# Graph attention and an expert layer on one core: where the first expert's weight tiles are loaded and split

## The chip, the cores and the metric

The kernel runs on one NeuronCore of a Trainium2 chip. The metric is the device time of one execution in microseconds. An execution was also recorded by the hardware profiler; its timeline counts from the start of its span.

## The reference, cut to what matters

```python
# x: (625, 512); src, dst: 10000 edges
def gnn(nodes, edge_index, W, b_w, a, b_a):
    h = nodes @ W + b_w                                   # 512 x 512
    s_dst, s_src = h @ a[:512], h @ a[512:]
    e = leaky_relu(s_dst[dst] + s_src[src] + b_a, 0.2)
    w = exp(e)
    denom = segment_sum(w, dst, 625)
    return segment_sum((w / denom[dst])[:, None] * h[src], dst, 625)

def ffn(x, rw, rb, w1, b1, w2, b2):                       # 8 experts, hidden 2048
    leaf = leaf_probs(x, rw, rb)                          # 8 leaves of a depth 3 tree
    h = gelu(einsum('nd,edh->neh', x, w1) + b1, exact)
    y = einsum('neh,ehd->ned', h, w2) + b2
    return einsum('ned,ne->nd', y, leaf)

x = x + gnn(layernorm(x), edges, W, b_w, a, b_a)
x = x + ffn(layernorm(x), rw, rb, w1, b1, w2, b2)
```

## The kernel before, in words

The 625 nodes are five blocks of 125 (NB = 5, TB = 125). Products in float32 are done as three matmuls on split operands: `hi` is a rounded copy (ScalarE), `lo` is the rest, a subtraction (VectorE, in one case GpSimd), and a product is hi x hi, hi x lo and lo x hi (`product`).

The program is written engine by engine, so each engine's order is the order of its code; the engines meet at semaphores.

**Graph stage.** The edges become a 625 x 625 matrix of counts: for each of 20 steps of four edge columns VectorE (and ScalarE, in `far`) writes one-hot rows, `one_hot_step(i)`, and TensorE sums their products (`count_steps`). Only three steps' rows are held at a time. Steps 0 to 6 are the first group, 7 to 13 the second, 14 to 19 the third; behind each group the counts are unpacked. Between them the normalized input is transposed block by block (`transpose_block`), split into `xt_hi` and `xt_lo`, and multiplied by the graph weight (`hidden_graph`). `scores(b)` adds the bias and takes two dot products with the vector `a`. These vectors and the bias are loaded into `xn`, which holds the normalized input until its last transposition, so SyncE issues them when five transpositions are done. From the scores come `diag`, the exponentials, the attention weights and the aggregation (`attend`, TensorE).

**Second layernorm.** For each block VectorE adds the aggregated result and takes mean and variance, GpSimd computes `rstd` (a power) and `shift`, ScalarE normalizes (for the last block VectorE), TensorE transposes, ScalarE and VectorE split; ScalarE also keeps an unsplit copy, `xt_raw`.

**Expert stage.** w1 comes in tiles of 256 hidden columns through two buffers `w1_raw`, w2 in tiles of 256 rows through two buffers `w2_raw`. The first tiles, six pieces of 128x512 (`FRONT_RAW`, FRONT_PIECES = 6), are split apart from the rest: the `hi` parts by ScalarE in `weight_hi`, the `lo` parts by GpSimd in `weight_lo`. Hidden tiles 0 and 1 of the first expert are computed plainly (`classic`), all others by a seven-product scheme (`strassen`) between output products (`output(e, q, t, b)`: t is one of two tiles of 128 hidden rows, b the block).

Before the change the graph weight is loaded into the two `w1_raw` buffers (line 108), so SyncE waits for `wg_ready` before it loads the first expert's tiles. ScalarE waits for these tiles ahead of `h_hi_part(0)` (lines 473 to 477). TensorE's last ten output products go block by block, both t of a block together (lines 1359 to 1361); t=1 of block 0 waits for `h_ready`, written behind the last gelu.

## Time and profile before

| | us |
|---|---|
| median of 3 runs | 971.29 (971.11 to 973.39) |
| profiled execution | 972.09 |
| its span | 970.2 |
| TensorE matmul busy | 949.4 (98%) |
| VectorE busy | 709.1 (73%) |
| ScalarE busy | 494.5 (51%) |
| GpSimd busy | 14.2 (1%) |

Read it so: the busy share of TensorE is a mean over stages; in the expert loop it is nearly full, in the first 130 us it has pauses. The mean granted clock of TensorE is 0.996 of full. What counts for a change is which wait ends last in the stretch that it touches, so the rows below are from the first 125 us and the last 15.

### The profile page before, as it was taken

Reading aid. Unit: us, or ns where it says so; the run is one execution under the profiler, and the core shown is the slowest. Engines: PE = TensorE matmul, PEld = TensorE weight load, DVE = VectorE, ACT = ScalarE, POOL = GpSimd, SP = SyncE. Lnnn points to the kernel's source line nnn. Section 1 sums busy time; section 2 is a strip of 40 time slices with the busy share of each in tenths; the row PEclk is TensorE's granted clock in tenths of the full one; section 3 lists DMA queues with packets and bytes.
Section 4 is the critical chain, followed back from the end, with each engine's and each line's share of the span. In section 5 each row is a group of like instructions: output and inputs, shape, how many; then the busy total and the mean of one; then the engine's idle time right before and its main releaser. Section 6 shows DMA issues by size and latency. Waiting matters only on the chain.

```text
span 970.2 us, 14981 instructions
## 1 busy us (share of the span) xinstructions
PE 949.4 (98%) x5293; PEld 847.9 (87%) x5293; DVE 709.1 (73%) x1350; ACT 494.5 (51%) x825; POOL 14.2 (1%) x30
## 2 busy tenths in 40 slices
PE   9888899999999999999999999999999999999997
PEld 8787698888888888888888888888888888888886
DVE  8899765777777776777677767777677777786764
ACT  7463364455555545545554554555455545555551
POOL 1000400000000000000000000000000000000000
PEclk9999999999999999999999999999999999999999
DMA  4400036222222232232222222222223222222201
GB/s 100 122 1 1 1 85 154 86 87 87 88 75 78 67 85 86 86 86 74 77 68 83 86 86 86 83 68 70 81 86 86 86 83 68 74 78 86 86 22 54
DMA packets 54782, 74.06 MB, mean 76 GB/s; under 512 B 3212, under 2 KB 36108, under 8 KB 54629
## 3 DMA queue, kind: packets, MB, share of 16 engines
q1 hardware_dynamic: 54754, 73.70, 25.8%
q8 instruction: 15, 0.25, 0.1%
q14 instruction: 13, 0.11, 0.0%
HBM read 72.41 MB, written 1.28 MB: 76 GB/s over the span
## 4 chain that ended last, share of the span: by engine, by line
PE 85%; DVE 9%; DMA 3%; POOL 1%; ACT 1%; issue 1%; SPq 0%; DVEq 0%; ACTq 0%
PE y_ps L1072 15%; PE y_ps L1073 15%; PE y_ps L1074 15%; PE r_ps L1072 13%; PE r_ps L1074 13%; PE r_ps L1073 13%; DMA w_raw<-in_w 2%; DVE oh_src L675 2%; DVE oh_dst L679 2%; POOL wb_lo L366 1%; DVE count L730 0%; DVE ex_sl L708 0%; DVE hg_lo L720 0%; DVE s_lo L923 0%; DVE stats L759 0%
## 5 line engine op out<-in xcount | busy, mean ns | idle before, releaser
L1072 PE MATMUL y_ps<-w_hi,h_hi 128*125 128x512 f32 x640 | 252.4, 394 | 1.6 <-DVE h_lo L929 1.6
L1073 PE MATMUL y_ps<-w_lo,h_hi 128*125 128x512 f32 x640 | 252.1, 394 | 0.0
L1074 PE MATMUL y_ps<-w_hi,h_lo 128*125 128x512 f32 x640 | 251.7, 393 | 0.0
L929 DVE TENSOR_TENSOR h_lo<-g,h_hi 128x314 fp32r<-128x314 f32 (+1 forms) x192 | 114.1, 595 | 143.6 <-ACT h_hi L530 143.6
L1074 PEld LDWEIGHTS y_ps<-w_hi,h_lo 128*125 128x125 f32 x640 | 118.8, 186 | 29.6
L1072 PEld LDWEIGHTS y_ps<-w_hi,h_hi 128*125 128x125 f32 x640 | 119.1, 186 | 11.3 <-DVE h_lo L929 2.1
L1073 PEld LDWEIGHTS y_ps<-w_lo,h_hi 128*125 128x125 f32 x640 | 118.8, 186 | 9.1
L1072 PE MATMUL r_ps<-s_hi,wt_hi 128*128 128x314 f32 x372 | 114.7, 308 | 0.9 <-DVE u L1007 0.9
L1074 PE MATMUL r_ps<-s_hi,wt_lo 128*128 128x314 f32 x372 | 115.2, 310 | 0.0
L1073 PE MATMUL r_ps<-s_lo,wt_hi 128*128 128x314 f32 x372 | 114.1, 307 | 0.0
L530 ACT ACTIVATE h_hi<-g 128x314 fp32r<-128x314 f32 (+1 forms) x192 | 106.5, 555 | 6.9
L563 ACT ACTIVATE wt_hi<-t_raw 128x1024 fp32r<-128x1024 f32 x62 | 65.8, 1061 | 86.1 <-DVE t_raw L952 86.1
L626 ACT ACTIVATE g<-z,b_now 128x314 f32<-128x314 f32 x62 | 34.6, 558 | 146.0 <-DVE z L1029 146.0
L551 ACT ACTIVATE g<-z_b,b_now 128x628 f32<-128x628 f32 x62 | 51.0, 822 | 77.6 <-DVE z_b L1039 77.6
L1072 PE MATMUL r_ps<-xt_hi,wb_hi 128*128 128x314 f32 x280 | 87.3, 312 | 0.3 <-issue 0.3
L1074 PE MATMUL r_ps<-xt_hi,wb_lo 128*128 128x314 f32 x280 | 86.5, 309 | 0.0
L1073 PE MATMUL r_ps<-xt_lo,wb_hi 128*128 128x314 f32 x280 | 86.2, 308 | 0.0
L1072 PEld LDWEIGHTS r_ps<-s_hi,wt_hi 128*128 128x128 f32 x372 | 70.3, 189 | 9.9 <-DVE u L1007 1.3
L970 DVE TENSOR_TENSOR w_lo<-w_raw,w_hi 128x1024 fp32r<-128x1024 f32 x63 | 77.2, 1225 | 0.6
L1073 PEld LDWEIGHTS r_ps<-s_lo,wt_hi 128*128 128x128 f32 x372 | 70.6, 190 | 8.0
L965 DVE TENSOR_TENSOR wt_lo<-t_raw,wt_hi 128x1024 fp32r<-128x1024 f32 x62 | 75.6, 1219 | 0.0
L1074 PEld LDWEIGHTS r_ps<-s_hi,wt_lo 128*128 128x128 f32 x372 | 70.1, 188 | 0.0
(160 smaller groups left out, 1550.6 us busy)
## 6 DMA issues: line engine op xcount, KB each, us to landing
w_raw<-in_w SPq DMA_DIRECT2D x128, 512.0 KB, 3.7
b_all<-in_b SPq DMA_DIRECT2D x1, 1920.0 KB
acc<-in_x SPq DMA_DIRECT2D x1, 1200.0 KB
out_x<-acc SPq DMA_DIRECT2D x5, 240.0 KB
w_raw<-in_w_gnn SPq DMA_DIRECT2D x1, 1024.0 KB, 11.8
xn<-in_a_vec SPq DMA_DIRECT2D x2, 240.0 KB
xn<-in_b_w SPq DMA_DIRECT2D x1, 240.0 KB
b_all<-in_b SPq DMA_DIRECT2D x1, 80.0 KB
```

What stands on the lines that cost most here:

```text
L530: act.activation(h_hi[q % 2][:, tile, cols], g[:, tile, cols], ACT.Copy).then_inc(h_hi_ready, 1)
L551: act.activation(g[:, 1, :], z_b[:], ACT.Gelu, bias=b1_now[:, 2 * q + 1:2 * q + 2]).then_inc(gelu_done, 1)
L563: act.activation(wt_hi[s][:], t_raw[:], ACT.Copy).then_inc(w1_hi_ready, 1)
L626: act.activation(g[:, 0, HW:NT], z21[:], ACT.Gelu, bias=b1_now[:, 2 * q:2 * q + 1]).then_inc(gelu_done, 1)
L675: one_hot = dve.tensor_scalar(oh_src[:, s, :], iota_src[:], edge_f[:, 0, col], None, ALU.is_equal)
L679: dve.tensor_scalar(oh_dst[:, s, :], iota_src[:, 0:OW], dst_lo[:, col], dst_val[:, col], ALU.is_equal, ALU.mult).then_inc(oh_ready, 1)
L929: dve.tensor_tensor(h_lo[q % 2][:, tile, cols], g[:, tile, cols], h_hi[q % 2][:, tile, cols].bitcast(F32), ALU.subtract).then_inc(h_ready, 1)
L965: dve.tensor_tensor(wt_lo[s][:], t_raw[:], wt_hi[s][:].bitcast(F32), ALU.subtract).then_inc(w1_ready, 1)
L970: dve.tensor_tensor(w2_lo[s][:], w2_raw[:, s, :, :], w2_hi[s][:].bitcast(F32), ALU.subtract).then_inc(w2_ready, 1)
L1072: pe.matmul(out_ap, lhs[0], rhs[0], start=start, stop=False, skip_group_check=onto)
L1073: pe.matmul(out_ap, lhs[0], rhs[1], start=False, stop=False, skip_group_check=onto)
L1074: return pe.matmul(out_ap, lhs[1], rhs[0], start=False, stop=stop, skip_group_check=onto)
```

## The change

The graph weight is loaded into the first 512 columns of each row of `xt_raw` instead of `w1_raw`. So SyncE loads the first w1 tiles and the first w2 tile right behind it, and the vectors after that, when the transpositions are done. ScalarE makes the six `hi` pieces in one go, behind `far(9)`, and VectorE the six `lo` pieces behind `one_hot_step(9)`; GpSimd's `weight_lo` is gone. VectorE's wait for the vectors stands behind these subtractions. `one_hot_step(8)` goes behind the first three `transposed_lo`. The last ten output products are reordered.

```diff
-            wg_raw = w1_raw[:].rearrange("p s k n -> p (s k n)").rearrange("p (k n) -> p k n", k=DK)
+            wg_raw = xt_raw[:, :, 0:D]
...
+            load_w1(0, 0)
+            load_w1(0, 1)
+            load_w2(0, 0)
             sp.wait_ge(tp_done, NB)
...
             sp.dma_start(ba_bc[:], b_a.partition_broadcast(TB)).then_inc(vec_in, 16)
-            sp.wait_ge(wg_ready, DK)
-            load_w1(0, 0)
-            load_w1(0, 1)
-            load_w2(0, 0)
             load_w2(0, 1)
...
-            def weight_lo(*pieces):
-                for m in pieces:
-                    pool.wait_ge(front_hi_ready, m + 1)
-                    pool.tensor_tensor(FRONT_LO[m], FRONT_RAW[m], FRONT_HI[m].bitcast(F32),
-                                       ALU.subtract).then_inc(front_ready, 1)
...
-                if b < 3:
-                    weight_lo(2 * b, 2 * b + 1)
...
-            far(9, 10)
+            far(9)
             for s in range(2):
                 act.wait_ge(w1_in[s], 16)
             act.wait_ge(w2_in[0], 16)
+            weight_hi(0, 1, 2, 3, 4, 5)
+            far(10)
             for b in range(NB):
                 h_hi_part(b)
-                if 1 <= b <= 3:
-                    weight_hi(2 * b - 2, 2 * b - 1)
...
-            graph_weight_lo(0)
-            graph_weight_lo(1)
-            one_hot_step(8)
-            graph_weight_lo(2)
-            graph_weight_lo(3)
+            for k in range(DK):
+                graph_weight_lo(k)
             for b in range(3):
                 transposed_lo(b)
+            one_hot_step(8)
             unpack(0)
             transposed_lo(3)
             transposed_lo(4)
+            one_hot_step(9)
+            for m in range(FRONT_PIECES):
+                dve.wait_ge(front_hi_ready, m + 1)
+                dve.tensor_tensor(FRONT_LO[m], FRONT_RAW[m], FRONT_HI[m].bitcast(F32),
+                                  ALU.subtract).then_inc(front_ready, 1)
             dve.wait_ge(vec_in, 112)
-            one_hot_step(9)
...
-            for b in range(NB):
-                for t in range(2):
-                    output(E - 1, QP - 1, t, b)
+            for t, b in ((0, 0), (0, 1), (0, 2), (0, 3), (1, 0), (0, 4), (1, 1), (1, 2), (1, 3), (1, 4)):
+                output(E - 1, QP - 1, t, b)
```

VectorE, around one-hot steps 8 and 9, before (`oh_src`, `oh_dst` are one-hot rows, `count` the unpacking, the first row that writes `xn` opens the scores of block 0):

```order
L715 TENSOR_TENSOR wg_lo<-w_raw,wg_hi 128x512 [waits wg_hi_ready] x2
L675 TENSOR_SCALAR oh_src<-iota_src,edge_f 125x626 [waits oh_used]
...
L715 TENSOR_TENSOR wg_lo<-w_raw,wg_hi 128x512 [waits wg_hi_ready] x2
L664 TENSOR_TENSOR xt_lo<-r_ps,xt_hi 128x4x125 [waits xt_hi_ready] x3
L686 TENSOR_SCALAR count<-packed 125x314 [waits packed_ready] x5
L692 TENSOR_SCALAR count<-packed 125x314 [waits dn_ready] x5
L664 TENSOR_TENSOR xt_lo<-r_ps,xt_hi 128x4x125 [waits xt_hi_ready] x2
L675 TENSOR_SCALAR oh_src<-iota_src,edge_f 125x626 [waits oh_used,vec_in]
...
L705 TENSOR_TENSOR xn<-r_ps,xn 125x512 [waits hg_done]
```

The same place on VectorE after (line numbers are those of the changed kernel):

```order
L705 TENSOR_TENSOR wg_lo<-xt_raw,wg_hi 128x512 [waits wg_hi_ready] x4
L654 TENSOR_TENSOR xt_lo<-r_ps,xt_hi 128x4x125 [waits xt_hi_ready] x3
L665 TENSOR_SCALAR oh_src<-iota_src,edge_f 125x626 [waits oh_used]
...
L676 TENSOR_SCALAR count<-packed 125x314 [waits packed_ready] x5
L682 TENSOR_SCALAR count<-packed 125x314 [waits dn_ready] x5
L654 TENSOR_TENSOR xt_lo<-r_ps,xt_hi 128x4x125 [waits xt_hi_ready] x2
L665 TENSOR_SCALAR oh_src<-iota_src,edge_f 125x626 [waits oh_used]
...
L773 TENSOR_TENSOR wb_lo<-w_raw,wb_hi 128x512 [waits front_hi_ready] x4
L773 TENSOR_TENSOR w_lo<-w_raw,w_hi 128x512 [waits front_hi_ready] x2
L695 TENSOR_TENSOR xn<-r_ps,xn 125x512 [waits hg_done,vec_in]
```

One-hot step 8 has moved behind the first three `xt_lo`, six subtractions stand ahead of the scores, and the wait for the vectors (`vec_in`) has moved from one-hot step 9 to the scores.

TensorE, the last ten output products, before (one product is three rows; each h_ready names one more part of the hidden tile):

```order
L1072 MATMUL y_ps<-w_hi,h_hi 125x512 [waits h_ready,w2_ready]
L1073 MATMUL y_ps<-w_lo,h_hi 125x512
L1074 MATMUL y_ps<-w_hi,h_lo 125x512
L1072 MATMUL y_ps<-w_hi,h_hi 125x512 [waits h_ready]
L1073 MATMUL y_ps<-w_lo,h_hi 125x512
```

and after:

```order
L1064 MATMUL y_ps<-w_hi,h_hi 125x512 [waits h_ready,w2_ready]
L1065 MATMUL y_ps<-w_lo,h_hi 125x512
L1066 MATMUL y_ps<-w_hi,h_lo 125x512
L1064 MATMUL y_ps<-w_hi,h_hi 125x512
L1065 MATMUL y_ps<-w_lo,h_hi 125x512
```

The second product no longer waits for a further part; the wait for the t=1 tile now stands at the fifth product.

## Rows read from the trace of the kernel before

**Rows 1.** VectorE timeline, start to 44 us; columns: start, length, engine, line, operation, tiles, shapes, count.
```profile
12.07 1.28 DVE L759 BATCH_NORM_STATS2 stats<-acc 125x6 f32<-125x512 f32 x2
...
27.22 1.29 DVE L715 TENSOR_TENSOR wg_lo<-w_raw,wg_hi 128x512 fp32r<-128x512 f32 x2
28.42 1.85 DVE L664 TENSOR_TENSOR xt_lo<-r_ps,xt_hi 128x500 fp32r<-128x500 f32 x3
...
37.36 0.39 DVE L675 TENSOR_SCALAR oh_src<-iota_src,edge_f 125x626 f16<-125x626 f16 x1 [3.60 <-DMA ba_bc<-in_b_a]
...
43.74 0.69 DVE L720 TENSOR_TENSOR hg_lo<-xn,hg_hi 125x512 fp32r<-125x512 f32 x1
```
**Rows 2.** TensorE timeline, graph stage; in brackets the idle time before and what ended it.
```profile
29.15 1.23 PE L1080 MATMUL r_ps<-ident,xn 125*128 125x125 f32 x8 [2.50 <-DVE xt_lo L664]
...
61.33 1.33 PE L1154 MATMUL r_ps<-ex_sl,ones_f 125*125 125x125 f32 x10 [0.45 <-DVE ex_sl L790]
```
**Rows 3.** SyncE timeline: the issue of the first vector.
```profile
30.42 0.35 SPq L294 DMA_DIRECT2D xn<-in_b_w  x1
```
**Rows 4.** ScalarE timeline, 43 to 47 us.
```profile
43.08 0.63 ACT L446 ACTIVATE hg_hi<-xn 125x512 fp32r<-125x512 f32 x1 [5.65 <-DMA w_raw<-in_w]
...
45.61 1.13 ACT L442 ACTIVATE wb_hi<-w_raw 128x512 fp32r<-128x512 f32 x2
```
**Rows 5.** Stretches of 1 us: length, then PE, PEld, DVE, ACT, POOL, clock, DMA share, GB/s.
```profile
13.00:14.00 1.00, 1.00 (x10) 1.00 (x9) 1.00 (x4) 0.97 (x3) 0.00 (x0) 1.00 0.04 16
...
38.00:39.00 1.00, 1.00 (x7) 0.77 (x6) 1.00 (x5) 0.00 (x0) 0.00 (x0) 1.00 1.09 363
```
**Rows 6.** GpSimd timeline, second layernorm.
```profile
107.60 2.55 POOL L366 TENSOR_TENSOR wb_lo<-w_raw,wb_hi 128x512 fp32r<-128x512 f32 x2
110.09 0.55 POOL L372 TENSOR_TENSOR rstd<-var_eps,minus_half 125x1 f32<-125x1 f32 x1
```
**Rows 7.** ScalarE timeline, second layernorm.
```profile
110.95 0.81 ACT L384 ACTIVATE xn<-acc,shift,rstd 125x512 f32<-125x512 f32 x1 [2.45 <-POOL shift L376]
...
117.43 0.81 ACT L384 ACTIVATE xn<-acc,shift,rstd 125x512 f32<-125x512 f32 x1 [1.03 <-POOL shift L376]
118.15 1.52 ACT L400 ACTIVATE xt_raw<-r_ps 128x500 f32<-128x500 f32 x3
```
**Rows 8.** TensorE timeline, second layernorm.
```profile
111.81 0.65 PE L1080 MATMUL r_ps<-ident,xn 125*128 125x125 f32 x4 [0.56 <-ACT xn L384]
...
115.15 0.62 PE L1080 MATMUL r_ps<-ident,xn 125*128 125x125 f32 x4 [0.59 <-ACT xn L384]
...
118.82 0.62 PE L1080 MATMUL r_ps<-ident,xn 125*128 125x125 f32 x4 [1.66 <-ACT xt_raw L400]
119.77 0.57 PE L1072 MATMUL r_ps<-xt_hi,wb_hi 128*128 128x314 f32 x1 [0.33 <-issue]
...
123.01 0.70 PE L1080 MATMUL r_ps<-ident,xn 125*128 125x125 f32 x4
```
**Rows 9.** VectorE timeline, end of the second layernorm.
```profile
117.20 0.75 DVE L850 SCALAR_TENSOR_TENSOR acc<-y_ps,rden,acc 125x512 f32<-125x512 f32 x1
...
120.78 0.54 DVE L884 TENSOR_SCALAR xn<-acc,moments,rstd 125x512 f32<-125x512 f32 x1
```
**Rows 10.** Stretches with the granted clock (third number from the right).
```profile
26.70:29.10 2.40, 0.00 (x0) 0.00 (x0) 2.40 (x7) 0.45 (x2) 0.00 (x0) 1.00 0.00 0
...
120.40:123.00 2.60, 2.60 (x11) 2.58 (x11) 0.92 (x2) 0.00 (x0) 0.00 (x0) 0.50 0.00 0
```
**Rows 11.** TensorE timeline, the last output products.
```profile
957.28 0.40 PE L1072 MATMUL y_ps<-w_hi,h_hi 128*125 128x512 f32 x1
...
959.77 0.50 PE L1072 MATMUL y_ps<-w_hi,h_hi 128*125 128x512 f32 x1 [1.63 <-DVE h_lo L929]
```
**Rows 12.** A stretch of 1 us during the stores, columns as in rows 5.
```profile
964.00:965.00 1.00, 1.00 (x6) 0.78 (x6) 0.39 (x1) 0.00 (x0) 0.00 (x0) 1.00 0.77 209
```
**Rows 13.** SyncE timeline: the last block's large store.
```profile
967.18 0.33 SPq L338 DMA_DIRECT2D out_x<-acc  x1
```

## The prediction

> **What bounds the kernel now.** I read the page's busy shares first: TensorE is busy nearly all the time, and in the steady expert loop nothing around the change alters its work, so a gain can only come from stretches in which TensorE waits on the path to the end. I then read the four engines' timelines over the first 160 us, the SyncE queue and the stretches with granted clock, and last the final 15 us. Three places matter.
>
> First, the graph stage. VectorE runs without a pause from 4 us, except at 37.36, where it has stood 3.60 us for the last of the small vectors [rows 1]. TensorE's own pause at 29.15 (2.50 us, for `xt_lo`) is followed by uninterrupted work until it waits for VectorE's `diag` at 61.33 [rows 2]. The reader is to see that VectorE, not TensorE, carries this stage. The vectors are issued at 30.42 [rows 3], so they land 37.36 - 30.42 = 6.9 us later. ScalarE stands 5.65 us for the first expert's tiles and so makes `hg_hi` late, at 43.08; its own two copies of such tiles take 1.13 us [rows 4].
>
> Second, the second layernorm. GpSimd's six subtractions stand in its queue between the small powers that give `rstd` and `shift`: two take 2.55 us, so the second `rstd` starts at 110.09 and not behind the first [rows 6]. ScalarE's normalizations therefore start 3.2 us apart, the second at 110.95 and the fourth at 117.43, and the copies `xt_raw` follow it [rows 7]. TensorE waits 0.56, 0.59 and 1.66 us for its transpositions [rows 8].
>
> Third, the end: TensorE does one product at 957.28 and stands 1.63 us until `h_lo` of the second tile is there, since the order asks for t=1 of block 0 second [rows 11].
>
> **Graph stage, step by step.** (1) The reordering near 25 us puts three `xt_lo` ahead of one-hot step 8. Two `wg_lo` take 28.42 - 27.22 = 1.20 us, 0.60 each [rows 1]. The first `xt_lo` moves ahead by one one-hot step, so the 2.50 us pause of TensorE shrinks to about 0.3 and the projections start 2.2 us earlier. I count this as nothing: VectorE had no pause there, does the same work in another order, and everything TensorE waits for later comes from VectorE. The 2.2 us come back as a longer wait ahead of the `diag` products (0.45 becomes about 2.7).
>
> (2) The wait for the vectors moves from ahead of one-hot step 9 to ahead of the scores, and six subtractions of 128x512 stand before it. They are of the shape of `wg_lo`: 6 x 0.60 = 3.60 us, which fills exactly the 3.60 us of pause. VectorE reaches the scores at 39.27 instead of 39.35. Are its inputs there? ScalarE is through its two `xt_hi` and the one-hot at about 30.0, needs six copies of about 0.53 us, and ends near 33.3; VectorE wants the first at 35.7. The vectors are issued at about 28.2 and land by 35.1, wanted at 39.3: 4 us of slack. Behind the new wait on VectorE stand the scores, and behind these everything; so this slack matters most. (3) `hg_hi` of block 0 no longer waits for a transfer; `hg_lo`, which began 0.20 us late at 43.74 [rows 1, 4], loses that. The sum for this stage is 0.08 + 0.20 = 0.3 us. Bounds: if the subtractions take 0.69 each (their busy length), 0.3 - 0.5 = -0.2; at GpSimd's 1.28 each it would be -3.8, but that is another engine, so I take the value of the nearest row, 0.60.
>
> (4) The transfers. Three loads of 0.5 MB are issued at 3 us, right behind x and the graph weight, which now lies in `xt_raw`. Before, all early traffic is over by 13 us [rows 5]; at the 363 GB/s shown for expert tiles at 38 us the 1.6 MB take 4.4 us more, so they are there before 20, wanted at 30. Even at a third of that rate they would be in time. SyncE gains nothing else, being idle. VectorE starts its statistics at 12.07 with no pause [rows 1], so x was already there although the graph weight was in flight behind it.
>
> **Second layernorm.** Without the subtractions `shift` of each block follows its variance by about 0.9 us. Normalization 1 moves from 110.95 to about 109.5, the one of block 2 from about 114.2 to 111.9 (now behind ScalarE's own `xt_hi`), and block 3's from 117.43 to 114.8. What is late next is TensorE's own aggregation of the last block plus ScalarE's copies. TensorE loses the waits of 0.56 and 0.59 and the restarts behind them, 1.5 us in all: VectorE can pick up the last block at 115.65 and not at 117.20 [rows 9]. `xt_raw` runs from 115.5 to 117.0 (before 118.15 to 119.67), and the first expert product starts at 117.1 instead of 119.77: 2.65 us. These twelve products run at half clock before: the granted clock is 0.50 from 120.40 to 123.00 [rows 10], which is the 1.2 GHz level; they take 123.01 - 119.77 = 3.24 us [rows 8]. At twice the clock they take half of that, 1.6, and a little for what does not scale; I take 1.8, so 1.4 us more can go. Before the fall TensorE had stood 1.66 us and done only four transpositions; now it stands about 0.55 and 0.45 us around the transposition of block 3. It also stood 2.40 us at 26.70 and kept the clock at 1.00 [rows 10], so I expect full clock. Then `xn` of block 4 must be there: by the 1.5 us GpSimd's power for it ends at 118.2 and `xn` moves from 120.78 to 118.3, done by 118.85 [rows 9]. The products end at 118.9. The last transposition moves from 123.01 to 118.95: 4.05 us. Router, table load and the first gelus follow rigidly, as does the chain over `s_lo` to the bias load and the expert tiles. Range: 2.65 (clock stays low) to 4.05.
>
> The Trainium skill, "TensorE: Matmul & The Clock Gate", section "Part 1: The HAM clock gate", states that the throttled state is the default and that activity releases it. By that page alone the remaining pauses could leave these products at 1.2 GHz; the sum would then take 2.65 and not 4.05 for this stage. The trace agrees that both levels occur and so leaves this a rival, below.
>
> **The end.** The new order has four products of t=0 first (957.28 to 960.06), while `h_lo` was there for the product of 959.77. The pause goes: of the ten products, three matmuls or 0.70 us each, nine stood from 959.77 on and now stand from 957.98 on, and the slower restart (0.50 us) goes too: 1.9 us. Price of the order: blocks 1 to 4 now end 0.7 us apart and not 1.4; VectorE's add takes 0.75 busy and SyncE's pair of stores about 0.7, so both just keep up. The stores are 0.25 MB each. The DMA engines show 209 GB/s at a share of 0.77 [rows 12], so some 270 at most: 0.93 us per block, four blocks 3.7 us from 963.65, ending at 967.4. Before, the last store was issued at 967.18 [rows 13] and would now be issued at 965.3, ending near 967.3. I take off 0.2: 1.7 us. Bounds: 0 (the stores end as before) and 1.9.
>
> **Sum.** 0.3 + 4.0 + 1.7 = 6.0 us. The profiled execution took 972.09 (span 970.2), so 966.1; the median of the runs is 0.8 lower, so 965.3.
>
> **Rivals.** (A) The clock stays at 1.2 GHz in the first expert products. For it: the pauses around them do not vanish, and the fall came here before. Against: the waits ahead shrink from 2.8 to about 1.0 us. Gain 6.0 - 1.4 = 4.6, so 966.7. The same could happen behind the longer wait for `diag`; VectorE is busy with other work for most of the time that twenty slower counts would add (2.6 us), so I put it at 0.4 at most.
> (B) The end gives nothing: the stores are bound by the DMA engines, whose traffic starts at the same time as before because block 0 ends at the same time. For it: in the middle of the stores the rate is 209 GB/s [rows 12], and 1.25 MB at that rate take 6.0 us, nearly the whole time from block 0's store to the end. Against: the share of 0.77 leaves room. Gain 4.3, so 967.0.
> (C) Slower: the three early loads share the DMA engines evenly with x. Place: VectorE's wait for x at 12.07, ahead of everything. The first 2.4 MB are through in the ten microseconds to 13 [rows 5], 240 GB/s. If five loads shared that evenly, x with its 1.25 MB would be among the last of 3.9 MB, near 20 us: a pause of 8 us less the 6.0 gained gives 973.3. It decides from the point at which x lands over 6 us after 12.07. Against: x was in by 12.07 while the graph weight still flew, which an even sharing would not give. The Trainium skill, "DMA: Bandwidth & Descriptors", section "Two DMAs through the same engine are not ordered", says that descriptors of one queue start in order but are pipelined; by its pipelining x could be a little late, and the trace's undelayed statistics speak for little.
> (D) The change does not do what it says: the expert tiles or vectors come late, and VectorE stands in front of the subtractions or the scores. Each microsecond there is lost at once; with 2 us it is 967.3.
>
> **How the numbers follow.** Forecast 0.66, with a range of its own of 964.4 to 966.2; (A) 0.13; (B) 0.10; (C) 0.04; (D) 0.04; what is left, 0.03, is a mixture near no change. (A) with (B) gives 968.4. The range for 8 in 10 is 964.0 to 967.6. This kernel tells about 0.3% (2.9 us) from no change. Faster: forecast, (A), (B) and most of (D): 0.93. Same 0.03, slower 0.04.
>
> **What would show it.** VectorE: no pause near 34 to 39, subtractions of 0.60, scores near 39.3; a pause ahead of them is (D). TensorE: about 2.7 us of wait before the `diag` products. GpSimd: powers directly behind each variance. The granted clock at 117 to 119: 1.00, or 0.50 for (A). The last transposition about 4.3 us earlier than 123.01. At the end, no pause behind 958 on the old scale and the last store 1.9 us earlier by itself, with the traffic ending at once; a longer traffic tail is (B). Statistics later than 12.07 are (C). The prediction is wrong if the gain up to 130 us is under 3 us, or if the end moves by under 1 us.

## The result and the profile after

| | before | after |
|---|---|---|
| median (lowest to highest) | 972.36 (971.11 to 973.40), 6 runs | 968.05 (965.78 to 968.78), 6 runs |
| ratio, 95% interval | | 0.9953 [0.9938, 0.9967] |
| profiled execution, span | 972.09, 970.2 | 968.60, 966.8 |

The change gains 4.3 us where I had forecast 6.0, and 968.05 lies above my range of 964.0 to 967.6. (The range counts from 971.3, the median of the three runs that I had; six runs of the kernel before have 972.36.) The six times of after do not form one cloud: two lie at 965.8 and four at 967.8 to 968.8.

**The graph stage** went as worked out. VectorE's timeline of the changed kernel (start, duration, engine, line, operation, count):

```profile
35.71 2.48 DVE L773 TENSOR_TENSOR wb_lo<-w_raw,wb_hi 128x512 fp32r<-128x512 f32 x4
38.12 1.28 DVE L773 TENSOR_TENSOR w_lo<-w_raw,w_hi 128x512 fp32r<-128x512 f32 x2
39.32 0.67 DVE L695 TENSOR_TENSOR xn<-r_ps,xn 125x512 f32<-125x512 f32 x1
...
43.49 0.69 DVE L710 TENSOR_TENSOR hg_lo<-xn,hg_hi 125x512 fp32r<-125x512 f32 x1
```

No wait for the vectors is left, the six subtractions take 3.6 us, the scores open at 39.32 (forecast 39.27), and `hg_lo` starts 0.25 us earlier than 43.74 [rows 1]. TensorE waits 2.41 us ahead of its `diag` products (forecast 2.7).

**The second layernorm** gained 1.0 us at its end, not 2.65. GpSimd does what I expected, one power behind each variance, where [rows 6] had subtractions between them:

```profile
106.98 0.54 POOL L364 TENSOR_TENSOR rstd<-var_eps,minus_half 125x1 f32<-125x1 f32 x1 [87.94 <-DVE var_eps L848]
...
108.83 0.54 POOL L364 TENSOR_TENSOR rstd<-var_eps,minus_half 125x1 f32<-125x1 f32 x1 [1.04 <-DVE var_eps L848]
...
110.68 0.54 POOL L364 TENSOR_TENSOR rstd<-var_eps,minus_half 125x1 f32<-125x1 f32 x1 [1.04 <-DVE var_eps L848]
```

But TensorE, which answers to [rows 8], ran the aggregation of the blocks at 1.2 GHz just there. Its timeline, and then the stretches (length, busy time and count of TensorE, weight loads, VectorE, ScalarE and GpSimd, granted clock, share of the DMA engines, GB/s):

```profile
107.55 0.39 PE L1162 MATMUL y_ps<-hg_lo,attn_hi 125*125 125x512 f32 x1
...
108.46 0.63 PE L1162 MATMUL y_ps<-hg_lo,attn_hi 125*125 125x512 f32 x1
108.89 0.63 PE L1164 MATMUL y_ps<-hg_hi,attn_lo 125*125 125x512 f32 x1
...
118.77 0.38 PE L1064 MATMUL r_ps<-xt_hi,wb_hi 128*128 128x314 f32 x1 [0.33 <-issue]
```

```profile
107.00:108.00 1.00, 1.00 (x7) 0.87 (x7) 0.97 (x2) 0.18 (x1) 0.71 (x2) 0.99 0.02 8
108.00:109.00 1.00, 1.00 (x4) 0.77 (x3) 0.93 (x5) 0.64 (x1) 0.17 (x1) 0.50 0.00 0
...
120.00:122.00 2.00, 2.00 (x17) 2.00 (x16) 0.58 (x2) 0.78 (x2) 0.00 (x0) 1.00 0.00 0
```

A matmul of 512 columns starts 0.43 us behind the last one in place of 0.23, and the reader sees the cause in the granted clock, the third figure from the right in the second stretch: 0.50. The fall that [rows 10] had at 120 us is gone, as forecast; another one stands 12 us earlier. The first expert product starts at 118.77, where I had 117.1 and before had 119.77. The last transposition starts at 120.59 (123.01 before, forecast 118.95).

**The end.** TensorE has no pause any more: its last ten products start 2.90 us earlier (954.38 against 957.28 [rows 11]; 2.42 of it were there at the last transposition, and no row shown here explains the other 0.5) and SyncE's last issue comes 4.62 us earlier. The span ends only 3.4 us earlier. SyncE's last issues, and what it waited for:

```profile
962.56 0.33 SPq L337 DMA_DIRECT2D out_x<-acc  x1
962.93 0.47 SPq L338 DMA_DIRECT2D out_x<-acc  x1
```

```profile
SPq L66 <- DMA out_x<-acc: 3.0, 1, 3.0
```

In the kernel before, the last issue starts at 967.55 and the same wait takes:

```profile
SPq L66 <- DMA out_x<-acc: 1.9, 1, 1.9
```

The DMA engines are full where [rows 12] had a share of 0.77:

```profile
962.00:963.00 1.00, 0.00 (x0) 0.00 (x0) 0.35 (x1) 0.00 (x0) 0.00 (x0) 1.00 1.04 330
963.00:964.00 1.00, 0.00 (x0) 0.00 (x0) 0.00 (x0) 0.00 (x0) 0.00 (x0) 1.00 0.85 279
```

So three questions: is the fall of the clock at 108 us part of the change or chance; what is the new order at the end worth; and what does each half of the front's edit give. The kernel before was timed beside each group of runs; its 76 executions have a median of 971.6 (969.5 to 973.9). Differences below are of medians, and ratios are to the kernel before of the same group. The groups are e2 to e5, e6 to e9, e10 to e13, e14 to e17, and e18 with e19; each ran on a chip of its own, and the kernel before has medians of 972.0, 971.6, 971.1, 970.9 and 971.9 in them. So a difference between runs of two groups is uncertain by about 1 us, and where it matters the gain on the group's own kernel before is given too.

### The profile page after: what moved, and what is told of

The parts are those of the page before. It is cut to its first block, busy times and chain, and to the rows that moved or that the text cites. A ratio compares the mean times of both kernels' runs of the same rounds, so it can differ in the third digit from the quotient of the medians.

```text
span 966.8 us, 14980 instructions
## 1 busy us (share of the span) xinstructions
PE 949.3 (98%) x5293; PEld 847.1 (88%) x5293; DVE 712.3 (74%) x1356; ACT 494.9 (51%) x825; POOL 6.9 (1%) x24
## 4 chain that ended last, share of the span: by engine, by line
PE 87%; DVE 8%; DMA 3%; ACT 1%; issue 1%; SPq 0%; DVEq 0%
PE y_ps L1064 15%; PE y_ps L1065 15%; PE y_ps L1066 15%; PE r_ps L1064 13%; PE r_ps L1066 13%; PE r_ps L1065 13%; DVE oh_src L665 2%; DMA w_raw<-in_w 1%; DVE oh_dst L669 1%; DMA acc<-in_x 1%; PE y_ps L1078 1%; DVE ex_sl L698 0%; DVE count L720 0%; PE y_ps L1161 0%; PE y_ps L1162 0%
## 5 line engine op out<-in xcount | busy, mean ns | idle before, releaser
L609 ACT ACTIVATE g<-r_ps,b_now 128x314 f32<-128x314 f32 x62 | 32.6, 525 | 73.7 <-PE r_ps L1066 73.7
```

Of the source, the lines that this page charges most:

```text
L609: act.activation(g[:, 0, 0:HW], r_ps[:, 0, 0:HW], ACT.Gelu, bias=b1_now[:, 2 * q:2 * q + 1]).then_inc(gelu_done, 1)
```

## Experiments on the clock

**e13_again**: the changed kernel once more.

> The changed kernel itself again, beside the three others on the same chip. By the theory that its clock falls by chance near 108 us, its times lie in two groups some 2 us apart around 965.8 and 968.3 again, wider than those of the kernels with mixed denominators, whose lowest and highest lie 1.2 to 1.4 us apart; rival: one group only, and the difference of the mixed ones (967.22 against 968.05) is no gain.

Measured 967.53 (965.53 to 969.51), ratio 0.9958 [0.9943, 0.9973]. Its profile has the fall at 107 us again. The twelve executions of the two series split by their mean granted clock: the five at 0.995 or 0.996 took 965.5 to 967.0 (mean 966.0), the seven at 0.992 to 0.994 took 967.8 to 969.5 (mean 968.5). The difference, 2.4 us, is more than the 1.56 us that the fall costs on the spot (11.79 us from GpSimd's first power to the first expert product in after, 10.23 in e5 below). Only two of the seven were profiled, and both show the fall; where the clock was low in the other five no trace shows. The pooled median of after is 967.9, a gain of 3.7 us on the pooled 971.6.

**e5_end_spaced**: its edit is at the end only, so its first 950 us are those of the changed kernel.

```diff
-(0, 0), (0, 1), (0, 2), (0, 3), (1, 0), (0, 4), (1, 1), (1, 2), (1, 3), (1, 4)
+(0, 0), (0, 1), (0, 2), (0, 3), (1, 0), (1, 1), (1, 2), (0, 4), (1, 3), (1, 4)
```

> The changed kernel with the wide products spread differently at the end: tile 1 of blocks 0, 1 and 2 stands ahead of tile 0 of block 4, so stores of blocks 0 and 1 leave about 0.7 us earlier and tile 1 of 2 one place earlier. Theory 1 (stores queue at the DMA engines): the earlier stores drain sooner, the last two land earlier, and the kernel is 0.3 to 0.7 us faster than the changed one. Rival (the time behind the last issue is a fixed cost of a store): the last issue is not moved and the time is the same within 0.1 us. Third: an accumulator or the cast of a block isn't ready for the products moved forward, and TensorE waits 0.3 us or more at the end.

Measured 967.91 (966.20 to 969.76), ratio 0.9962 [0.9950, 0.9974]: no faster than the changed kernel; the end is taken up below. Its profile is the witness for the clock. The same instructions in the same order, and the clock stays up here; a stretch, and GpSimd's and TensorE's timelines:

```profile
108.00:109.00 1.00, 1.00 (x6) 0.76 (x5) 0.97 (x4) 0.01 (x1) 0.73 (x2) 1.00 0.00 0
```

```profile
106.34 0.55 POOL L364 TENSOR_TENSOR rstd<-var_eps,minus_half 125x1 f32<-125x1 f32 x1 [87.54 <-DVE var_eps L848]
```

```profile
110.16 1.01 PE L1072 MATMUL r_ps<-ident,xn 125*128 125x125 f32 x8
...
116.57 0.39 PE L1064 MATMUL r_ps<-xt_hi,wb_hi 128*128 128x314 f32 x1 [0.34 <-issue]
```

GpSimd's first power is at 106.34 here, so the first expert product comes 10.23 us behind it. My prediction had 117.1 - 106.83 = 10.27; before it was 119.77 - 106.83 = 12.94. So the 2.65 us are real where the clock is granted, and the fall at 108 is not a property of the new order alone.

The two profiles differ earlier too. In after the clock is low once before this place, from 73.8 to 80.7 us; in e5 it is low twice, from 60.9 to 64.3 and from 74.5 to 77.9. The stretch from 78 to 80 us in after, then in e5:

```profile
78.00:80.00 2.00, 2.00 (x10) 1.73 (x9) 2.00 (x7) 1.15 (x2) 0.00 (x0) 0.50 0.00 0
```

```profile
78.00:80.00 2.00, 2.00 (x17) 2.00 (x16) 2.00 (x7) 0.93 (x2) 0.00 (x0) 1.00 0.00 0
```

GpSimd's first power comes 0.64 us earlier in e5 than in after, and with the 1.56 us behind it the first expert product comes 2.2 us earlier. At TensorE's last product 1.45 us of that are left (959.65 against 961.10).

**e4_den_mix**: the changed kernel with the row of twenty narrow products broken up.

```diff
-            for ib in (3, 4):
-                for jb in range(NB):
-                    m = denominator(ib, jb, r_ps[0:TB, 0, 2 * ib:2 * ib + 2])
-                m.then_inc(den_done, 1)
             pe.wait_ge(packed_ready, 3 * NB)
+            pairs = [(ib, jb) for ib in (3, 4) for jb in range(NB)]
             for jb in range(NB):
+                for ib, kb in pairs[2 * jb:2 * jb + 2]:
+                    d = denominator(ib, kb, r_ps[0:TB, 0, 2 * ib:2 * ib + 2])
+                    if kb == NB - 1:
+                        d.then_inc(den_done, 1)
                 m = attend(3, jb, (0, 1))
```

> The changed kernel, but the twenty two-column denominator products of blocks 3 and 4, which ran in a row at 103 to 105 us, stand in fours between the five wide aggregation products of block 3. Theory 1 (the clock falls at 108 because TensorE did little work in that row of narrow products): the granted clock stays at 1.00 from 108 to 111, the seven aggregation products behind take 0.40 and not 0.63 us each, the first expert product is 1 to 1.5 us earlier than 118.77, and the kernel gains 1 to 1.5 us on the changed one, about 966.8. Rival: the clock falls because of the pauses between 106 and 111, in which TensorE waits for GpSimd; then it falls here too and the time is that of the changed kernel within 0.3 us. Third: the denominators come up to 1 us later and hold the reciprocals of blocks 3 and 4, and the kernel loses up to 1 us.

Measured 967.22 (966.62 to 967.98), ratio 0.9950 [0.9936, 0.9963]; its five executions all have a mean clock of 0.996, and in its profile

```profile
108.00:109.00 1.00, 1.00 (x8) 0.91 (x7) 0.93 (x5) 0.53 (x1) 0.28 (x1) 1.00 0.00 0
```

```profile
117.10 0.38 PE L1064 MATMUL r_ps<-xt_hi,wb_hi 128*128 128x314 f32 x1 [0.33 <-issue]
```

the first product starts 10.24 us behind the power. The third possibility (later reciprocals) did not show. The gain on the changed kernel is 0.7 us in the median, at the edge of what the scatter lets one see; the scatter itself shrank from 3.0 to 1.4 us. No execution falls into the slower group of e13, but they are no faster than its faster one: the spans average 964.9 us, those of the five faster executions 964.1.

**e17_before_mix**: the same edit on the kernel before.

> The kernel before with the denominators of blocks 3 and 4 mixed into the aggregation of block 3, and nothing else. It tells whether the fall of the clock at 119 to 124 us in the old kernel comes from the row of narrow products too. Theory 1 (a fall follows a stretch with little work in TensorE, and in the old kernel that is the wait of 1.66 us at 117 to 119): no change of the time, the two groups near 970.3 and 972 stay. Rival (the row of narrow products brings the next fall, whenever it comes): the fall at 119 to 124 is gone in the profile and the time is 1 to 1.4 us below 971.6.

Measured 971.66 (970.02 to 972.98), ratio 1.0004 [0.9994, 1.0013]: no gain. In the old kernel the edit buys nothing. The fall at 119 to 124 is gone in its profile, but it is gone in e2's too, which has no such edit; so the times decide, and they are with theory 1's "no change". Its reason does not hold: the wait ahead of the products, 1.65 us, stands in both profiles without a fall behind it. Among the 76 executions of the kernel before, the spans average 969.6 us at a mean clock of 0.993 and 969.4 at 0.996: the two groups of after are not found there.

**What the profiles say together.** Of the eleven profiles in which the narrow products stand in a row, four have the fall at this place (after, e3, e13 and e18), and these are exactly the four in which the earlier fall, between 69 and 81 us, was a long one of 6.9 us; in the other seven no early fall lasted longer than 3.5 us. In all four the second fall begins 27 us behind the end of the first. (The kernel before and e16 have a fall too, but later, at 119.8 and 116.7.) Of the nine profiles with the products spread, four had a long early fall too (e4, e7, e8, and e11 at 61 us) and none fell there. That fits an interplay of the narrow row and of where the run happens to stand in time, but four against four profiles is no proof, and I leave the cause open. What is shown: the fall comes and goes between executions of the same instructions. It costs 1.5 us on the spot: from power to product it takes 11.76 to 11.79 us in the four profiles and 10.23 to 10.26 in the ten with the same order of GpSimd's powers and no fall. The 2.4 us between the two groups of times are more than this one fall; 0.2 us of them lie outside the span, and what the rest is stays open, as no execution of the faster five was profiled.

The Trainium skill, "TensorE: Matmul & The Clock Gate", section "What's actually happening", states that the gate's monitoring runs freely and is not started by the kernel, so that the point of a transition shifts between runs. The traces agree: e5 and after have the same instructions up to their last 10 us, and their clock falls at 60.9 and 74.5 us in one, at 73.8 and 108.0 in the other.

## Experiments on the two halves of the front's edit

**e3_front_only**: the changed kernel with the old order of the last ten products (t inside b).

> The changed kernel with the old order of the last ten products. Theory 1 (the clock took the gain): the part at the front is worth about 3.8 us (2.4 to 2.5 at the second layernorm, 0.2 in the graph stage, the rest at a later stretch), so the time is about 0.5 us over that of the changed kernel, some 968.5; in its profile the granted clock is near 0.50 in the microseconds 108 to 111. Rival (my prediction): the front is worth 4.3 us when the clock is granted there, so a run whose profile shows full clock from 108 to 111 has its first expert product at about 117.2 in place of 118.77. If the fall at 108 is a matter of chance it is gone in some profile; if it belongs to the order it stands in this one too.

Measured 969.06 (966.72 to 969.68), ratio 0.9962 [0.9949, 0.9974]: 2.6 us under the pooled before, 2.9 under that of its group. Two of its six runs, at a clock of 0.996, took 966.7 and 967.1, the other four 969.0 to 969.7: the same two groups.

**e16_loads_alone**: as e3, but the six subtractions go from VectorE back to GpSimd, two behind the `shift` of each of the first three blocks.

```diff
-            for m in range(FRONT_PIECES):
-                dve.wait_ge(front_hi_ready, m + 1)
-                dve.tensor_tensor(FRONT_LO[m], FRONT_RAW[m], FRONT_HI[m].bitcast(F32),
-                                  ALU.subtract).then_inc(front_ready, 1)
...
+                if b < 3:
+                    for m in (2 * b, 2 * b + 1):
+                        pool.wait_ge(front_hi_ready, m + 1)
+                        pool.tensor_tensor(FRONT_LO[m], FRONT_RAW[m], FRONT_HI[m].bitcast(F32),
+                                           ALU.subtract).then_inc(front_ready, 1)
```

> The kernel before with the early loads, their early halves on ScalarE and the changed kernel's order of VectorE's graph steps alone: the subtractions stay on GpSimd between its powers, the end has the old order. Theory 1 (the early loads free VectorE's 3.6 us wait by themselves; moving the subtractions to VectorE spends them again and gains 2.65 us at the second layernorm, a net loss of about 1 us): the time is below that of the changed front with the old end (969.06) by 0.5 to 1 us, about 968.3. Rival (my prediction's account: the gain of the front is GpSimd's powers): this kernel gains 0.3 us on the one before, about 971.5.

Measured 966.94 (966.59 to 967.55), ratio 0.9957 [0.9944, 0.9970]: 2.1 us below e3 with its subtractions on VectorE, 1.0 of it when each is taken against the kernel before of its group (gains of 4.0 and 2.9), and as fast as the whole change. VectorE, GpSimd and TensorE:

```profile
35.65 0.68 DVE L700 TENSOR_TENSOR xn<-r_ps,xn 125x512 f32<-125x512 f32 x1
```

```profile
102.89 0.54 POOL L364 TENSOR_TENSOR rstd<-var_eps,minus_half 125x1 f32<-125x1 f32 x1 [83.91 <-DVE var_eps L849]
...
103.65 2.56 POOL L373 TENSOR_TENSOR wb_lo<-w_raw,wb_hi 128x512 fp32r<-128x512 f32 x2
106.15 0.56 POOL L364 TENSOR_TENSOR rstd<-var_eps,minus_half 125x1 f32<-125x1 f32 x1
```

```profile
115.82 0.38 PE L1065 MATMUL r_ps<-xt_hi,wb_hi 128*128 128x314 f32 x1 [0.33 <-issue]
```

The scores open at 35.65, with no pause ahead of them. The powers are 3.26 us apart again and the first product stands 12.93 us behind the first power, as before the change; but the power is at 102.89 and not at 106.83. VectorE sets the graph stage, so 3.7 us saved at 35 us arrive whole at 103 us. Against e3 the power is 3.85 us earlier and the way from power to product 1.15 us longer (2.7 without e3's clock fall), so the work moved makes 3.85 - 2.7 = 1.15 us. Theory 1 holds, its loss of about 1 us included: the rival's 971.5 is out, and what the medians show beyond 1 us can be the clock and the chips. The clock falls in both profiles, in e3 at 107.8 us and in e16 at 116.7.

**e6_mix_gpsimd_lo**: the same move of the subtractions, made on e4.

> The changed kernel with the mixed denominators (the form whose clock did not fall at 108 us), but the six subtractions of the first expert tiles are back on GpSimd, two each behind its first three steps. Theory (GpSimd's subtractions held the second layernorm): its powers come 3.25 us apart again, and the first expert product comes 12.9 us behind GpSimd's first power in place of 10.24, so the kernel is about 2.7 us slower than the same with the subtractions on VectorE, some 969.9; at the graph stage VectorE is up to 0.8 us freer but waits for the vectors as before. Rival (the clock alone made the old layernorm late): the first product stays within 0.5 us of 10.24 behind the power.

Measured 966.76 (965.39 to 967.08), ratio 0.9950 [0.9937, 0.9963]. The expected 969.9 failed: I had counted only the second layernorm. The first product does come 12.9 us behind the power (theory right), but the power had moved to 102.75. This is the run that showed what the subtractions cost on VectorE. In the times little is left of it: 966.76 against e4's 967.22, and a gain of 4.8 us on the group's kernel before in both.

**e12_loads_behind**: e6 with the three early loads issued behind the vectors.

```diff
-            load_w1(0, 0)
-            load_w1(0, 1)
-            load_w2(0, 0)
             sp.wait_ge(tp_done, NB)
...
             sp.dma_start(ba_bc[:], b_a.partition_broadcast(TB)).then_inc(vec_in, 16)
+            load_w1(0, 0)
+            load_w1(0, 1)
+            load_w2(0, 0)
             load_w2(0, 1)
```

> The changed kernel with mixed denominators and with the subtractions on GpSimd between its powers (966.76), but the loads of the first expert tiles are issued behind the vectors again, as in the kernel before. Theory (what the early loads bring is that the vectors and tiles no longer land together): the DMA engines carry tiles and vectors at once from 30 us, the vectors land 1 to 2 us later than 35.5, ScalarE waits for the tiles before it splits them and the graph's halves come behind that, and the kernel loses 2 to 4 us: 968.8 to 970.8. Rival (the early loads bring nothing, the order of VectorE's steps does): the time is within 0.5 us of 966.76.

Measured 972.05 (970.79 to 973.21), ratio 1.0010 [1.0001, 1.0018]: 5.3 us lost. The direction was right, the mechanism only half. The vectors were not late: VectorE's scores open at 35.45 without a wait, because the reordering near 25 us issues the vectors at 27.94 and not at 30.42 [rows 3], and because VectorE now asks for them behind one-hot step 9 and not ahead of it. ScalarE and VectorE paid:

```profile
40.68 2.19 ACT L437 ACTIVATE wb_hi<-w_raw 128x512 fp32r<-128x512 f32 x4 [11.02 <-DMA w_raw<-in_w]
```

```profile
45.60 0.69 DVE L715 TENSOR_TENSOR hg_lo<-xn,hg_hi 125x512 fp32r<-125x512 f32 x1 [5.88 <-ACT hg_hi L441]
```

So both are needed: the earlier transpositions and the later place of the wait end VectorE's pause, and the early loads let ScalarE split the tiles before `hg_hi` is due.

**e10_gpsimd_early**: the changed kernel with the subtractions on GpSimd as soon as each piece is split, where GpSimd is idle: the loop over `FRONT_PIECES` leaves VectorE's code and stands in GpSimd's behind its first power.

```diff
             pool.tensor_tensor(rstd[:], var_eps[:], minus_half[:], ALU.pow).then_inc(rstd_ready, 1)
+            for m in range(FRONT_PIECES):
+                pool.wait_ge(front_hi_ready, m + 1)
+                pool.tensor_tensor(FRONT_LO[m], FRONT_RAW[m], FRONT_HI[m].bitcast(F32),
+                                   ALU.subtract).then_inc(front_ready, 1)
```

> The changed kernel, but the six subtractions of the first expert tiles run on GpSimd as soon as ScalarE has split each piece (about 31 to 40 us), where GpSimd has nothing to do until 107 us; VectorE no longer has them, and GpSimd's powers at the second layernorm stay free. Theory (the 3.6 us that VectorE spends on them at 35.7 lie on the path, since the vectors have now landed by then): the scores start near 35.5 and not at 39.3, GpSimd's first power comes near 103 and not at 107, the first expert product 10.2 us behind it (11.8 where the clock falls), and the kernel gains 3 to 3.7 us on the changed one: about 964.5 in the median. Rival: VectorE still waits for the vectors, or GpSimd's work slows VectorE's by a shared way to the memory, so that less than 1.5 us is gained.

Measured 968.77 (967.56 to 969.78), ratio 0.9974 [0.9963, 0.9985]: not 3 to 3.7 us faster but 0.9 slower (1.2 against e13 of the same group). VectorE and GpSimd:

```profile
34.18 1.33 DVE L673 TENSOR_SCALAR oh_dst<-iota_src,dst_lo,dst_val 125x314 f16<-125x314 f16 x1
35.43 1.41 DVE L669 TENSOR_SCALAR oh_src<-iota_src,edge_f 125x626 f16<-125x626 f16 x1
...
40.84 0.68 DVE L699 TENSOR_TENSOR xn<-r_ps,xn 125x512 f32<-125x512 f32 x1
```

```profile
30.68 7.29 POOL L363 TENSOR_TENSOR wb_lo<-w_raw,wb_hi 128x512 fp32r<-128x512 f32 x4 [11.48 <-ACT wb_hi L436]
37.93 2.60 POOL L363 TENSOR_TENSOR w_lo<-w_raw,w_hi 128x512 fp32r<-128x512 f32 x2
```

Five one-hot rows that take 0.37 us alone take 1.30 to 1.41, the length of one subtraction on GpSimd, and GpSimd's own are stretched (four took 7.29; two take 2.55 in [rows 6]). The scores open at 40.84, later than with the work on VectorE. The rival of a shared way to memory is what these rows look like.

**e11_early_mix_spaced**: the same with the two other edits.

> The same with the subtractions early on GpSimd, and with both edits of the runs before: the denominators mixed into the aggregation of block 3 and tile 1 of blocks 0 to 2 ahead of tile 0 of block 4. Theory: the three gains add up: 966.6 (mixed and spaced) less 3.2 to 3.7 us, some 963.1, with less scatter than the one without the mixing. Rival: what starts earlier waits for later transfers instead (some 150 us, where TensorE waits 0.5 to 1.2 us on the way to a tile) and under 2.5 us is left.

Measured 968.19 (967.42 to 969.86), ratio 0.9968 [0.9956, 0.9980]. The expected 963.1 fell with e10, for the same cause: the scores open at 40.40.

**e14_sub_in_gaps**: the subtractions on VectorE, one in each of six later pauses.

```diff
-            for m in range(FRONT_PIECES):
+            def front_lo(m):
                 dve.wait_ge(front_hi_ready, m + 1)
...
             def weights_lo(jb):
+                front_lo(jb + 1)
                 dve.wait_ge(attn_hi_ready, jb + 1)
...
+            front_lo(0)
             dve.wait_ge(dn_added, NB)
```

> The changed kernel with VectorE's six subtractions of the first expert tiles (0.60 us each) moved from 35.7 us, where VectorE never waits afterwards until 80 us, into the six pauses of 0.56 to 0.79 us that it has between 80 and 103 us while it waits for ScalarE. Theory 1 (they cost the graph stage all of their 3.6 us): the scores start at 35.5 and not at 39.3, GpSimd's first power comes 3.0 to 3.7 us before 106.98, and the kernel gains 2.5 to 3.7 us on the changed one (967.5 to 968), so 964 to 965.3. Rival (something else sets the graph stage's length, and e6 was early only by its clock): less than 1 us.

Measured 962.90 (962.60 to 963.44), ratio 0.9916 [0.9902, 0.9930]: 5.0 us below the changed kernel, and the best of all beside e15 and e19, which share its front. VectorE in after, with the pause, then VectorE and TensorE in e14:

```profile
90.12 0.81 DVE L812 TENSOR_TENSOR attn_lo<-ex_lin,attn_hi 125x626 fp32r<-125x626 f32 x1 [0.63 <-ACT attn_hi L427]
```

```profile
35.44 0.67 DVE L695 TENSOR_TENSOR xn<-r_ps,xn 125x512 f32<-125x512 f32 x1
...
80.04 0.68 DVE L773 TENSOR_TENSOR wb_lo<-w_raw,wb_hi 128x512 fp32r<-128x512 f32 x1
...
85.11 0.68 DVE L773 TENSOR_TENSOR wb_lo<-w_raw,wb_hi 128x512 fp32r<-128x512 f32 x1
85.75 0.81 DVE L813 TENSOR_TENSOR attn_lo<-ex_lin,attn_hi 125x626 fp32r<-125x626 f32 x1
```

```profile
112.84 0.39 PE L1066 MATMUL r_ps<-xt_hi,wb_hi 128*128 128x314 f32 x1 [0.34 <-issue]
```

The subtraction ends where `attn_lo` may start; the pause of 0.6 us that stood there is used up. GpSimd's first power is at 102.60 and the first product 10.24 us behind it, 5.9 us ahead of the changed kernel's. Both gains are kept: 3.9 us at the scores and 2.65 us in the layernorm. Its mean clock is 0.997 or 0.998 in all four runs, so a part of the 5.0 us is the clock: against e5, whose profile has no fall at 108 either, the first product is 3.7 us earlier, and against the five faster executions of the changed kernel the four are 3.1 us faster. The subtractions in the pauses are worth 3 to 4 us.

**e15_gaps_mix_spaced**: e14 with the spread denominators and the spaced end.

> The same with the mixed denominators and the spaced end. Theory: what these gave before (967.5 to 966.6) comes on top: 963 to 964. Rival: the wait for a later tile near 150 us (0.5 to 1.2 us so far) takes back what starts earlier, and this one stays over 964.5.

Measured 963.16 (962.86 to 963.25), ratio 0.9919 [0.9905, 0.9933]. Nothing comes on top: neither e14's profile nor its mean clock shows a fall near 108 us that the spreading could avoid.

## Experiments on the end

**e2_end_only**: the kernel before with the new order at the end and nothing else.

> The kernel before with the new order of the last ten products alone; everything ahead of them is as before. Theory 1 (the transfers took the gain): the last products end 1.9 us earlier, but the four stores that closed the last four adds now lie some 0.7 us apart, queue at the DMA engines, and land more than 3 us behind the last issue in place of 2.35; the kernel gains about 0.5 us, and the share of the DMA engines is near 0.9 or above in the last 3 us. Rival (my prediction): the stores cost 0.2 us, the kernel gains 1.7 us, and the span ends 2.5 us behind the last issue. Rival 2: the end order itself moves the clock, and TensorE's end moves by other than 1.9 us.

Measured 970.78 (970.11 to 971.92), ratio 0.9991 [0.9982, 1.0000]: 0.9 us (1.2 on its group's kernel before).

**e9_mix_old_end** and **e18_gaps_old_end**: e4 and e14 with the old order.

> The changed kernel with the mixed denominators and the old order of the last ten products. With the clock out of the comparison this gives what the new order is worth: theory 1, 0.5 us (967.7 here against 967.22, 1.9 us of TensorE less 1.3 to 1.5 us behind the last issue); my prediction's 1.7 us would put this one at 968.9. The time behind the last issue is 4.5 us by both.

> The kernel with the subtractions in VectorE's pauses (962.9 us, four runs within 0.8 us), with the old order of the last ten products. Its small scatter gives the worth of the new order without the clock in it. Theory 1 (the stores take most of it back): TensorE and the last issue are 1.9 us later, but the end of the run comes 4.5 us behind the last issue in place of 5 to 6, so this one is slower by 0.4 to 0.9 us, 963.3 to 963.8. My prediction's 1.7 us puts it at 964.6.

e9 measured 967.15 (966.89 to 967.98), ratio 0.9955 [0.9942, 0.9968]: the new order is worth nothing there (e4 967.22). And e18 964.51 (963.37 to 966.51), ratio 0.9924 [0.9912, 0.9936], 1.6 us over e14; two of its six runs had a lower clock, and the four at 0.998 average 964.1, 1.1 us over e14's. With e2 and the step from e3 (969.06) to after (967.9) the new order gave 0.9, 0.0, 1.6 and 1.1 us; all but the first compare runs of two groups. My term was 1.7 in each.

**e7_mix_two_stores_out**: e4 without storing blocks 1 and 2.

> The changed kernel with the mixed denominators, but the output of blocks 1 and 2 is not stored (it leaves that part of the output out). Theory 1 (the stores of the new end queue at the DMA engines): from SyncE's last issue to the end of the run it takes 4.5 to 4.7 us, as with the old order, in place of 5.7 to 6.0, and the kernel is 1.0 to 1.5 us faster than the same with all stores, about 965.9. Rival (a store has a fixed time that the order doesn't change, or SyncE's issues are the bound): the time from the last issue stays over 5.5 us.

Measured 966.37 (965.26 to 967.72), ratio 0.9943 [0.9930, 0.9956], 0.85 us under e4, but in another group (gains of 5.2 and 4.8 on their own kernels before). SyncE's wait for the last store fell back to the old length, against 3.3 in e4's profile:

```profile
SPq L66 <- DMA out_x<-acc: 1.9, 1, 1.9
```

```profile
SPq L66 <- DMA out_x<-acc: 3.3, 1, 3.3
```

The wait is 1.9 to 2.0 us in all six profiles with the old order and 2.2 to 3.3 in the eight with the new order and all stores. So the stores do queue at the DMA engines, as far as one profile with two of them left out can show it. But in this profiled run 6.1 us passed from the last issue to the end of the execution, not the 4.5 to 4.7 expected: 3.4 of them lie outside the span.

**What lies outside the span.** This part, the time of a run less its span, is 1.7 to 2.0 us in all 76 executions of the kernel before and in the 34 of kernels with the old end (e3, e9, e16, e17, e18). In the 82 with the new or the spaced end and all stores it is over 2.3 us in 25, up to 3.4, which makes 0.3 us in the mean. The trace shows no instruction there, and what it is I can't say.

**e8_mix_spaced** and **e19_gaps_spaced**: e4 and e14 with e5's spaced order.

> The changed kernel with both edits: the denominators mixed into the aggregation of block 3, and tile 1 of blocks 0 to 2 ahead of tile 0 of block 4 at the end. Theory 1: the clock stays up from 108 to 111 and the last issue is followed by 4.9 us and not 6.0, so the kernel is 0.7 to 1.1 us faster than with the mixed denominators alone (967.22), some 966.2. Rival: the spaced order gains nothing in the median, as it seemed when the clock disturbed the comparison (967.91 against 968.05).

> The same kernel with the spaced order of the last ten products (tile 1 of blocks 0, 1 and 2 ahead of tile 0 of block 4). Theory 1 (the queue at the DMA engines is what the new order costs, and earlier stores drain it): 0.3 to 0.7 us faster than 962.9. Rival (the last two stores set the end, and the order of the others doesn't matter): within 0.2 us of it.

e8 measured 966.60 (966.14 to 967.36), ratio 0.9947 [0.9934, 0.9960], 0.6 under e4; and e19 963.02 (962.00 to 963.35), ratio 0.9906 [0.9891, 0.9920], 0.1 over e14. The spacing saves 0.6 us in one pair and nothing in the other and in e5, and none of these differences is clear of the 1 us between groups. Within one group, e19 is 1.5 us under e18 with the old order. In the profiles of the spaced kernels SyncE still waits 2.3 to 3.2 us for the last store: the last two blocks close 0.7 us apart in both orders.

## Why the prediction missed, point by point

- **Graph stage, 0.3 us: right**, to 0.05 us at the scores and 0.03 at `hg_lo`. A part of it was lost again before 107 us, where the profiled run stayed at 1.2 GHz two microseconds longer (to 80.7, before to 78.9), and GpSimd's first power came at 106.98 and not ahead of 106.83. What I did not see is the other side of the same sum. I wrote of the vectors "4 us of slack"; this slack was the pause of 3.6 us, freed by the reordering, the later place of the wait and the early loads, and the change spends it on the subtractions (e16, e14).
- **Second layernorm, the 2.65 us of GpSimd's queue: right** where the clock is granted (10.23 and 10.24 us from power to product in e5, e4 and e14 against the forecast 10.27).
- **Clock, "so I expect full clock", 1.4 us: the step that failed.** The products at 118 us did run at 2.4 GHz. But the sum took full clock for all of TensorE's work ahead of them too, and gave a fall there no term: in after's profile it came at 108.0 us and took 1.56 us of the 2.65. I had counted as a gain of the change what comes and goes between executions: e2 has the old front and full clock at 120 us. The profile of before on which I built the sum was one of those with the fall, and I looked for the fall only where that profile had it. By their mean clock 7 of 12 executions of after are of the slower kind, 2.4 us over the others; the two of them that were profiled fall at 107.4 and 108.0 us. Rival (A) had the price of the first about right, with a chance of 0.13, and the wrong place. The fall that (A) also feared behind the longer wait for `diag`, at most 0.4 us, is in e5's profile at 60.9 us, and GpSimd's power is not late there.
- **The end, 1.7 us: mis-sized.** TensorE's and SyncE's part came nearly as worked out: from the first of the last ten products to the last issue it takes 8.55 us and not 10.27, 1.7 less where I had 1.9. Behind it I had taken off 0.2 us for the stores, on the ground that a share of 0.77 leaves room. It took off 1.1 us in the profiled run (5.67 against 4.54 us from last issue to end) and 0.1 to 1.7 in the pairs. My bound of some 270 GB/s for the engines was too low as well: they moved 330 in the stretch at 962 us. Rival (B) named the cause, with 0.10.
- **Sum.** The two rivals together had been put at 968.4, a gain of 2.9 us. The profiled spans differ by 3.4, the medians by 4.3 (3.7 pooled), so 968.05 is near their case, and that it comes as near as 0.35 us is in part luck, since the kernel before was taken at 971.3. My range ended at 967.6 because I gave their product next to no weight, though nothing tied one to the other.
- **Rivals (C) and (D): excluded.** VectorE's statistics waited 0.25 us for x, and tiles and vectors were in time.

## What to carry to other kernels

When a change ends an engine's wait and fills it with moved work, price both apart: the wait that goes is a gain of its own, and the moved work may fit into later pauses of the same engine, where it cost nothing and was worth 3 to 4 us here, about as much as the whole change. Before a fall of the clock in one profile is booked as a cost that a change removes, look at the scatter of the kernel's own times and mean clocks, and profile it more than once: two groups 2 us apart can mean that a fall is dealt out anew in each execution. At the end of a kernel, take the time from the last issue to the end as a quantity of its own: stores that close nearer together give back what the engines gained.

## What the runs showed of the hardware that I had not expected

- Fp16 one-hot rows of VectorE take 0.37 us alone, and five of them 1.30 to 1.41 us while GpSimd subtracts fp32 tiles; VectorE's int32 unpacking in the same stretch (five in 1.24 us) is not slowed, while GpSimd's four subtractions stretch from 5.1 to 7.3 us. The Trainium skill, "SBUF — State Buffer", section "Who interferes with whom", states that VectorE's two-port modes, which tensor_scalar can enter, and GpSimd take a shared pair of ports by turns, each blocking the other for a whole instruction. The trace agrees in size: each row became as long as one subtraction.
- The same program keeps TensorE at 2.4 GHz at 108 us in one execution and runs it at 1.2 GHz in another, which costs 1.5 us on the spot.
- A part of the execution outside the span grows from 1.8 us to as much as 3.4 in 25 of 82 executions, only with the denser order of the last products.
